# One reduction for two guard products in an attention and feed-forward kernel on eight cores

## The chip, the cores and the metric

The kernel runs on one Trainium2 chip, as the same program on 8 cores, each with its own 4 of the 32 sequences. The metric is the device time of one execution in microseconds, that of the slowest core. Each core has a TensorE (PE) for products, a VectorE (DVE), a ScalarE (ACT), a GpSimd (POOL), and a SyncE (SP), whose queue issues all DMAs here.

## The reference, cut to what matters

```python
x = x + xattn(layernorm(x), ctx, ctx)          # 8 heads of 64, sequences of 64 channels x 512 positions
x = x + ffn(layernorm(x))                      # two 512 x 512 layers, int8 fake quantization of rows and weights

def xattn(q, k, v):
    qh, kh, vh = Wq q, Wk k, Wv v              # per sequence, split in 8 heads
    qh = softmax(qh, over the 64 channels of a head) * 64 ** -0.5
    kh = softmax(kh, over the 512 positions)
    out = (kh vh^T)^T qh, heads joined         # a 64 x 64 context per head
    out = Wo out + bo
    return out / max(norm of out over channels, 1e-12) * g * 8

def ffn(h):
    h = layernorm(h) * gamma + beta
    h = gelu(fakequant(h) fakequant(w1)^T + b1)
    return fakequant(h) fakequant(w3)^T + b3   # scale of a row: its largest absolute value / 127
```

## The kernel before, in words

A core works through its 4 sequences (b = 0 to 3) one after the other, overlapped, and then through two groups (g = 0: sequences 0 and 1, g = 1: sequences 2 and 3) of the feed-forward part. Each engine has one queue, written out in full, and stands still while its next instruction waits for a semaphore.

- `guard(b, n)` (line 1062) is one product of 512 columns into one of the two banks of the PSUM tile A, in turn. n = 0 to 3 gives logits of keys, n = 4 to 7 of queries. It serves only for the maxima: `maximum(b, n)` on DVE (line 744) reduces that one bank, 512 elements of each row, to the negated maximum (n < 4) or the eight maxima of the heads. guard i waits for the maximum of guard i - 2, as one bank is refilled while the other is read.
- `k_row(b)` and `q_rows(b)` on PE turn the four maxima of keys or queries into rows, and ACT copies them beside the weights. `logits(b, n)` then makes two products into a bank of B, whose second subtracts the maximum, and ACT takes the exponent.
- `kv(b, j)` (line 1129, two product records each) sums keys times context in G, `m_rows(b)` (line 1141) multiplies by Wv and Wo, made into one in `a_products` (line 1275), DVE normalises (`m_sums`, `m_normalise`), and `attend(b, j)` (line 1159) gives the output of 128 positions, which DVE divides (`head_sums`, `divide`) and POOL adds over the heads (`halve`).
- The input's layer norm is done by small DVE steps: `input_stats`, `input_moments`, `rsqrt`, `input_shift`. `c_lo`, `q_lo` and `wk_lo` subtract rounded copies.
- The weights of the feed-forward part arrive as two transfers of 1024 KB. SP issues the first (line 249) behind 16 other loads and without a wait, and the second (line 255) when the context rows are used up. `weight_max(i, p)` on DVE (line 806) takes the largest value of rows; `weight_max(i, 0)` waits for the transfer.
- `keep_warm(stage, n)` (line 1258) issues n filling products of 512 columns, whose results nobody reads: 24 at the start, 3 in the head of the attention and 60 in the tail.
- In the tail each group goes through `ffn_transpose`, `ffn_bias` (a product with a diagonal, that opens the sum in PSUM), `ffn_matmul`, and DVE and ACT steps between. Group 1 works in two halves of 256 columns in the two banks of A.

The lines of PE that matter most for the steps below: line 1074 is a guard, 1112 and 1113 the logits of keys, 1115 and 1116 those of queries, 1129 kv, 1159 attend, 1220 `ffn_transpose`, 1238 `ffn_bias`, 1254 `ffn_matmul`, 1266 a filling product.

Of the kernel before, what the change touches and what calls it, by code (L numbers as in the profile page):

```python
# [28 lines left out]
P = 128  # L29
# [11 lines left out]
WARM_MATMULS = 11  # L41
# [12 lines left out]
    "warm", "magic", "neg_magic", "identb", "wk_lo0", "q_sel", "g8", "ident16",  # L54
# [24 lines left out]
def build(nc, x2, c2, ctxT, xg, wq2, wk2, wv, woT, bo, g2, rowsB, w1, w3, out):  # L79
# [14 lines left out]
    with ExitStack() as es:  # L94
# [172 lines left out]
        def _(pool):  # L267
# [93 lines left out]

            memset("ones_c0", cA[0][C:KK, :].bitcast(F32), 1.0)
            memset("ident", ident[:, :], 0.0)
            memset("M0", Mblk[0][:, :, :], 0.0)
            memset("nmk0", nmk[:, :, :, :], 0.0)
            memset("nmq0", nmq[:, :, :, :], 0.0)
            affine("ident1", ident, ALU.not_equal, 1.0, 0, [-1, P], 1)
            memset("ones_c3", cA[3][C:KK, :].bitcast(F32), 1.0)
            memset("hsel", hsel[:, :], 1.0)
            memset("ones_c2", cA[2][C:KK, :].bitcast(F32), 1.0)  # L370
            memset("M1", Mblk[1][:, :, :], 0.0)
            wk_lo1()
            memset("ones_c1", cA[1][C:KK, :].bitcast(F32), 1.0)
            wq_lo()
            affine("hsel1", hsel, ALU.is_ge, 0.0, C * GUARD, [1, HID], -C)
            memset("A1", Aext[C:KK, :, C:C + 1], 1.0)
            memset("A0", Aext[0:C, :, C:C + 1], 0.0)
            memset("M0a", Mblk[0][0:C, :, P:P + 1], 1.0)
            memset("M1a", Mblk[1][0:C, :, P:P + 1], 1.0)
            affine("hsel2", hsel, ALU.is_ge, 0.0, C - 1 - C * GUARD, [-1, HID], C)  # L380
            c_lo(1)
            memset("M0b", Mblk[0][C:P, :, P + 1:MW], 1.0)
            memset("A2", Aext[C:KK, 1:H, 0:C], 0.0)
            c_lo(2)
            q_n(1)
            memset("M1b", Mblk[1][C:P, :, P + 1:MW], 1.0)
            q_lo(1)
            q_n(2)
            c_lo(3)
            q_lo(2)  # L390
            halve(0, 0, 1)
            weight_rows(0, 0)
            halve(0, 0, 2)
            halve(0, 0, 3)
            weight_rows(0, 1)
            q_n(3)
            weight_rows(0, 2)
            weight_rows(0, 3)
            halve(0, 1, 1)
            halve(0, 1, 2)  # L400
            halve(0, 1, 3)
# [4 lines left out]
            first_bias_scaled()  # L406
            halve(1, 1, 1)
            halve(1, 1, 2)
            halve(1, 1, 3)
            weight_rows(1, 0)  # L410
# [4 lines left out]
            halve(2, 0, 2)  # L415
            weight_rows(1, 3)
            halve(2, 0, 3)
# [14 lines left out]
        def _(act):  # L432
# [122 lines left out]
            prep_c(0)  # L555
            c_again(0)
            wk_hi()
            wq_hi()
            c_again(1)
            k_row(0)  # L560
            prep_q(0)
            exp(0, 0)
            exp(0, 1)
            prep_c(1)
# [3 lines left out]
            prep_c(3)  # L568
            q_again(0)
            exp(0, 3)  # L570
            a_copy(1)
            q_rows(0)
            kv_copy(0)
# [5 lines left out]
            exp(0, 7)  # L579
            exp(1, 0)  # L580
            exp(1, 1)
            c_again(2)
# [4 lines left out]
            c_again(3)  # L587
            prep_q(2)
            q_again(2)
            exp(1, 4)  # L590
            scales_copy(0)
            kv_copy(1)
            exp(1, 5)
            k_row(2)
            exp(1, 6)
            exp(1, 7)
            prep_q(3)
            q_again(3)
            exp(2, 0)
            exp(2, 1)  # L600
            q_rows(2)
            exp(2, 2)
# [3 lines left out]
            kv_copy(2)  # L606
            inverses_copy(0)
            exp(2, 4)
            exp(2, 5)
            exp(2, 6)  # L610
            k_row(3)
# [3 lines left out]
            exp(3, 1)  # L615
            q_rows(3)
            exp(3, 2)
# [7 lines left out]
            weight_copy(0, 1)  # L625
            weight_copy(1, 0)
            diagonal(0, 0)
            first_round(0)
            square(2)
            transposed(0, 0, 0)  # L630
            transposed(0, 0, 1)
            square_last()
            weight_copy(1, 1)
            gelu_table()
            first_gelu()
            variance(1)
            scales_copy(1)
            first_round(1)
            diagonal(1, 0)
            inverses_copy(1)  # L640
            transposed(1, 0, 0)
            transposed(0, 1, 0)
            diagonal(0, 1)
            transposed(0, 1, 1)
# [6 lines left out]
        def _(dve):  # L651
# [92 lines left out]
            def maximum(b, n):  # L744
                i = 8 * b + n
                if i == 0:
                    dve.wait_ge(pool_done, max(pool_at("nmk0"), pool_at("nmq0")))
                dve.wait_ge(guard_t, i + 1)
                if n < 4:
                    ins = dve.tensor_reduce(nmk[:, b, n, GUARD:KK], guard_bank(i), AX, ALU.max, negate=True)  # L750
                else:
                    ins = dve.tensor_reduce(nmq[:, b, n - 4, GUARD:KQ], guard_bank(i).rearrange("p (h d) -> p h d", h=H), AX, ALU.max,  # L752
                                            negate=True)
                ins.then_inc(max_v, 1)
# [145 lines left out]
            c_lo0()  # L900
            wk_lo0()
            input_stats(0)
            maximum(0, 0)
            maximum(0, 1)
            input_moments(0)
            maximum(0, 2)
            maximum(0, 3)
            rsqrt("p0", "w", "seed", "s", "q1", "q2", "r", "y")
            input_shift("p0")
            q_n0()  # L910
            input_stats(1)
            q_lo0()
            q_sel()
            input_moments(1)
            rsqrt("p1", "w", "seed", "s")
            maximum(0, 4)
            input_stats(2)
            maximum(0, 5)
            maximum(0, 6)
            maximum(0, 7)  # L920
            rsqrt("p1", "q1")
            input_stats(3)
            maximum(1, 0)
            rsqrt("p1", "q2", "r", "y")
            maximum(1, 1)
            input_shift("p1")
            input_moments(2)
            maximum(1, 2)
            maximum(1, 3)
            input_moments(3)  # L930
            weight_max(0, 0)
            rsqrt("p2", "w")
            m_sums(0)
            m_normalise(0, 0)
            rsqrt("p2", "seed")
            maximum(1, 4)
            m_normalise(0, 1)
            rsqrt("p2", "sq")
            maximum(1, 5)
            rsqrt("p2", "s", "q1")  # L940
            weight_max(0, 1)
            head_sums(0, 0)
            rsqrt("p2", "q2")
            maximum(1, 6)
            divide(0, 0)
            g_scale()
            rsqrt("p2", "r", "y")
            maximum(1, 7)
            weight_max(0, 2)
            maximum(2, 0)  # L950
            weight_max(0, 3)
            input_shift("p2")
            weight_scale(0)
            maximum(2, 1)
            head_sums(0, 1)
            divide(0, 1)
            identity_copy("ident16", ident16)
# [518 lines left out]
```

## Time and profile before

| what | value |
|---|---|
| median of 3 runs | 96.21 us (96.14 to 96.47) |
| profiled execution, its own time | 96.2 us |
| its span, slowest core (core 2) | 94.5 us (cores 94.3 to 94.5) |
| outside the span | 1.7 us |
| granted TensorE clock, all cores | 1.00 |
| busy: PE, DVE, ACT, POOL | 90.9, 75.1, 57.3, 53.0 us |

Busy time says little of PE here, since filling products count as busy. The chain of waits in order of time says more: it shows which piece of work followed which without a gap. Three stretches are to be kept apart: the head up to about 11.5 us, in which inputs arrive; the attention up to 71.7 us; and the tail, in which the filling products are.

### The profile page before, as it was taken

The page shows a single profiled execution, that of the slowest core. Times are in us where ns is not written, and L with a number is a line of the kernel's source. Part 1 is how long each engine was busy: PE and PEld are TensorE (multiplying, and loading weights), DVE is VectorE, ACT ScalarE, POOL GpSimd, SP SyncE. Part 2 cuts the span into 40 slices and gives each one's busy share as a digit, 9 for nine tenths or more (in the row PEclk, how much of TensorE's full clock was granted, in tenths as well). Part 3 has the DMA queues.
Part 4 walks back from the last instruction along what each step waited for, and adds up shares of the span by engine and source line. Part 5 has one row for each costly group of instructions (what it writes and reads, how often), then busy time and mean ns, then how long its engine had stood idle before and what let it go on. Part 6 is the DMA issues. An engine that isn't in the chain of part 4 may idle for free.

```text
span 94.5 us, 1735 instructions; the slowest of 8 cores (94.3 to 94.5 us)
## 1 busy us (share of the span) xinstructions
PE 90.9 (96%) x559; PEld 59.6 (63%) x563; DVE 75.1 (79%) x221; ACT 57.3 (61%) x122; POOL 53.0 (56%) x72
## 2 busy tenths in 40 slices
PE   4976999999999999999999999999899999999998
PEld 1322574466854878877678777758897355665562
DVE  1099999989999689996965988789979889935940
ACT  5514399588746965955467785463769965476300
POOL 6899838426000898899675736789788100059100
DMA  0699996000000049993000000000000000000023
GB/s 21 189 170 276 204 327 260 0 0 7 3 0 0 0 121 358 297 243 104 0 0 0 0 7 0 0 0 0 0 0 3 0 7 0 0 0 0 0 111 111
DMA packets 2810, 6.66 MB, mean 71 GB/s; under 512 B 498, under 2 KB 1138, under 8 KB 2418
## 3 DMA queue, kind: packets, MB, share of 16 engines
q1 hardware_dynamic: 2802, 6.56, 24.6%
q8 instruction: 4, 0.07, 0.3%
q14 instruction: 4, 0.03, 0.2%
HBM read 6.04 MB, written 0.52 MB: 69 GB/s over the span
## 4 chain that ended last, share of the span: by engine, by line
PE 89%; POOL 4%; DVE 3%; ACT 1%; issue 1%; POOLq 0%
PE G L1129 15%; PE U L1159 14%; PE U L1266 14%; PE A L1074 8%; PE B L1112 4%; PE B L1115 4%; PE B L1113 4%; PE B L1116 4%; PE G L1141 3%; PE G L1266 3%; PE A L1254 2%; PE A L1238 2%; PE A L1159 2%; PE B L1254 2%; PE B L1238 2%; PE X L1173 1%
## 5 line engine op out<-in xcount | busy, mean ns | idle before, releaser
L1129 PE MATMUL G<-Ek,cT 128*65 128x512 f32 x32 | 16.3, 592 | 0.0
L1159 PEld LDWEIGHTS U<-Mblk,Eq 128*128 128x128 f32 x112 | 14.2, 190 | 2.6 <-issue 1.7
L1159 PE MATMUL U<-Mblk,Eq 128*128 128x130 f32 x112 | 15.2, 278 | 0.3 <-ACT Eq L486 0.3
L1266 PE MATMUL U<-warm 128*128 128x512 bf16 x59 | 15.2, 379 | 0.1
L486 ACT ACTIVATE Ek<-B 128x512 f32<-128x512 f32 x16 | 9.2, 592 | 6.9 <-PE B L1113 6.7
L750 DVE TENSOR_REDUCE nmk<-A 128x1 bf16<-128x512 f32 x16 | 10.8, 678 | 0.7 <-PE A L1074 0.5
L752 DVE TENSOR_REDUCE nmq<-A 128x8 bf16<-128x512 f32 x16 | 10.7, 681 | 0.3 <-PE A L1074 0.2
L486 ACT ACTIVATE Eq<-B 128x512 f32<-128x512 f32 x16 | 9.0, 590 | 3.0 <-PE B L1116 2.7
L1266 PEld LDWEIGHTS U<-warm 128*128 128x128 bf16 x63 | 6.0, 98 | 6.6 <-issue 1.7
L784 DVE TENSOR_TENSOR V<-U,rs 128x512 f32<-128x512 f32 x14 | 9.6, 686 | 0.3
L1074 PE MATMUL A<-cS,wkS 128*128 128x512 f32 x16 | 8.4, 545 | 1.4 <-DVE nmk L750 0.7
L318 POOL TENSOR_TENSOR t<-V 128x512 f32<-128x512 f32 x6 | 8.0, 1335 | 3.0 <-DVE V L784 2.9
L1266 PE MATMUL G<-warm 128*128 128x512 bf16 x24 | 7.8, 469 | 1.3 <-DVE magic L898 1.3
L305 POOL TENSOR_SCALAR qn<-x_rows,ry_p,nmr 64x512 f32<-64x512 f32 x3 | 2.3, 764 | 11.2 <-DVE nmr L742 8.0
L360 POOL TENSOR_TENSOR xr<-xr,Ek 128x512 f32<-128x512 f32 x2 | 2.5, 1274 | 10.2 <-ACT Ek L506 10.2
L1115 PE MATMUL B<-qS,wqS 128*128 128x512 f32 x16 | 8.1, 506 | 0.0
L1112 PE MATMUL B<-wkS,cS 128*128 128x512 f32 x16 | 7.9, 492 | 0.0
L1074 PE MATMUL A<-wqS,qS 128*128 128x512 f32 x16 | 7.5, 473 | 0.0
L777 DVE RECIPROCAL rs<-U 128x8 f32<-128x8 f32 x14 | 2.9, 204 | 5.0 <-PE U L1159 4.8
L1116 PE MATMUL B<-qA,wqA 72*128 72x512 f32 x16 | 6.4, 398 | 0.0
L1113 PE MATMUL B<-wkA,cA 65*128 65x512 f32 x16 | 6.3, 397 | 0.0
L1074 PEld LDWEIGHTS A<-cS,wkS 128*128 128x128 f32 x16 | 3.0, 189 | 4.3 <-DVE nmk L750 1.2
(175 smaller groups left out, 200.3 us busy)
## 6 DMA issues: line engine op xcount, KB each, us to landing
fw_raw<-w SPq DMA_DIRECT2D x1, 1024.0 KB, 7.1
c_rows<-w SPq DMA_DIRECT2D x1, 1024.0 KB, 5.5
ffn_rows<-rowsB SPq DMA_DIRECT2D x1, 1024.0 KB, 9.7
c_rows<-c SPq DMA_DIRECT2D x4, 128.0 KB, 5.4
x_rows<-x SPq DMA_DIRECT2D x4, 128.0 KB, 5.3
xr<-xg SPq DMA_DIRECT2D x2, 256.0 KB, 6.0
cT<-ctxT SPq DMA_DIRECT2D x1, 390.0 KB, 6.2
wk_raw<-wk SPq DMA_DIRECT2D x1, 256.0 KB, 3.0
```

What stands on the lines that cost most here:

```text
L486: act.activation(dst, B[n % 2][:, :], ACT.Exp).then_inc(exp_a, 1)
L750: ins = dve.tensor_reduce(nmk[:, b, n, GUARD:KK], guard_bank(i), AX, ALU.max, negate=True)
L752: ins = dve.tensor_reduce(nmq[:, b, n - 4, GUARD:KQ], guard_bank(i).rearrange("p (h d) -> p h d", h=H), AX, ALU.max, negate=True)
L784: dve.tensor_tensor(V[j // 2][:, j % 2, :, :].rearrange("p (q h) c -> p q h c", q=NP), u_buffer(b, j)[:, :].rearrange("p (q s) -> p q s", ...
L1074: pe.matmul(guard_bank(i), lhsT, rhs, start=True, stop=True).then_inc(guard_t, 1)
L1112: pe.matmul(bank, cS[b][:, cols], wkS[:, :], start=True, stop=False)
L1113: last = pe.matmul(bank, cA[b][:, cols], wkA[b % 2][:, :], start=False, stop=True)
L1115: pe.matmul(bank, wqS[:, cols], qS[b][:, :], start=True, stop=False)
L1116: last = pe.matmul(bank, wqA[:, cols], qA[b][:, :], start=False, stop=True)
L1129: last = pe.matmul(G[0:KK, :], cT[:, b, j, :], Ek[b % 2][:, j, :], start=j == 0, stop=j == NJ - 1)
L1159: last = pe.matmul(bank[:, q * UW:q * UW + MW], Eq[b][:, q, j * P:(j + 1) * P], Mblk[b % 2][:, q, :], start=True, stop=True)
L1266: pe.matmul(bank[:, 0:512], warm[:, 0:P], warm[:, :], start=True, stop=True)
```

## The change

Guards are issued in pairs. Only the first of a pair waits, and `maxima(b, n)` reduces both banks of A (1024 elements of each row) in one instruction, so that 32 reductions become 16, and the next pair waits for it. `ffn_bias` and `ffn_matmul` do one half per call. Beside that the queues of PE, DVE, ACT and POOL are put in another order in many places. SP's queue is the same. The numbers of filling products are the same in all (24, 3 and 60), in other places.

```diff
+            def maxima(b, n):
                 i = 8 * b + n
-                dve.wait_ge(guard_t, i + 1)
+                dve.wait_ge(guard_t, i + 2)
                 if n < 4:
-                    ins = dve.tensor_reduce(nmk[:, b, n, GUARD:KK], guard_bank(i), AX, ALU.max, negate=True)
+                    ins = dve.tensor_reduce(nmk[:, b, n:n + 2, GUARD], A[:, :].rearrange("p (t s) -> p t s", t=2), AX, ALU.max, negate=True)
...
             def guard(b, n):
-                if i >= 2:
-                    pe.wait_ge(max_v, i - 1)
+                if i >= 2 and n % 2 == 0:
+                    pe.wait_ge(max_v, i // 2)
...
# DVE's queue, head
             identity_copy("identb")
             c_lo0()
+            input_stats(0)
+            input_moments(0)
+            rsqrt("p0", "w")
+            maxima(0, 0)
+            rsqrt("p0", "seed", "s", "q1", "q2", "r", "y")
+            maxima(0, 2)
+            input_shift("p0")
             wk_lo0()
...
             q_n0()
+            q_lo0()
             input_stats(1)
+            input_moments(1)
+            maxima(0, 4)
+            rsqrt("p1", "w")
+            input_stats(2)
+            rsqrt("p1", "seed")
+            weight_max(0, 0)
+            maxima(0, 6)
+            rsqrt("p1", "s")
+            input_stats(3)
             q_sel()
+            maxima(1, 0)
+            rsqrt("p1", "q1", "q2", "r", "y")
             input_moments(2)
+            input_shift("p1")
+            maxima(1, 2)
             input_moments(3)
+            weight_max(0, 1)
             m_sums(0)
             m_normalise(0, 0)
+            weight_max(0, 2)
             m_normalise(0, 1)
+            weight_max(0, 3)
+            rsqrt("p2", "w")
+            maxima(1, 4)
...
# ACT's queue, head
             wq_hi()
-            c_again(1)
+            prep_q(0)
             k_row(0)
-            prep_q(0)
+            prep_c(1)
...
# POOL's queue, head
+            memset("nmk0", nmk[:, :, :, :], 0.0)
+            memset("ident", ident[:, :], 0.0)
+            affine("ident1", ident, ALU.not_equal, 1.0, 0, [-1, P], 1)
...
+            c_lo(1)
             memset("M1a", Mblk[1][0:C, :, P:P + 1], 1.0)
+            wq_lo()
             affine("hsel2", hsel, ALU.is_ge, 0.0, C - 1 - C * GUARD, [-1, HID], C)
+            q_n(1)
+            q_lo(1)
+            memset("ones_c3", cA[3][C:KK, :].bitcast(F32), 1.0)
             c_lo(2)
+            c_lo(3)
+            halve(0, 0, 1)
...
# PE's queue, head
             guard(0, 1)
+            keep_warm("start", 6)
+            guard(0, 2)
+            guard(0, 3)
+            keep_warm("start", 6)
+            k_row(0)
             keep_warm("start", 2)
+            a_products()
             logits(0, 0)
+            guard(0, 4)
+            guard(0, 5)
             logits(0, 1)
             logits(0, 2)
             kv(0, 0)
+            logits(0, 3)
+            guard(0, 6)
+            guard(0, 7)
             kv(0, 1)
             kv(0, 2)
             guard(1, 0)
+            guard(1, 1)
             q_rows(0)
             kv(0, 3)
+            keep_warm("head", 1)
             logits(0, 4)
             guard(1, 2)
+            guard(1, 3)
             keep_warm("head", 1)
             logits(0, 5)
             logits(0, 6)
             m_rows(0)
             k_row(1)
+            logits(0, 7)
             keep_warm("head", 1)
             guard(1, 4)
+            logits(1, 0)
             guard(1, 5)
             logits(1, 1)
             attend(0, 0)
             kv(1, 0)
+            guard(1, 6)
             guard(1, 7)
...
# PE's queue, tail, from the residual of group 1
             residual_transpose(1)
+            keep_warm("tail", 7)
             weight_scales(1)
+            keep_warm("tail", 11)
+            ffn_transpose(0, 1, 0)
+            keep_warm("tail", 3)
             weight_inverses(1)
+            keep_warm("tail", 5)
             ffn_transpose(1, 0, 0)
             ffn_transpose(1, 0, 1)
+            ffn_bias(1, 0, 0)
+            ffn_bias(1, 0, 1)
+            ffn_matmul(1, 0, 0)
+            ffn_matmul(1, 0, 1)
+            ffn_bias(0, 1, 0)
+            keep_warm("tail", 2)
+            ffn_matmul(0, 1, 0)
+            keep_warm("tail", 3)
+            ffn_transpose(1, 1, 0)
+            ffn_bias(1, 1, 0)
+            ffn_transpose(1, 1, 1)
+            ffn_bias(1, 1, 1)
+            keep_warm("tail", 1)
+            ffn_matmul(1, 1, 0)
+            ffn_matmul(1, 1, 1)
+            keep_warm("tail", 13)
```

In the kernel before, DVE reached `weight_max(0, 0)` behind `maximum(1, 3)`, and ACT's copy `k_row(0)` stood ahead of `prep_q(0)`; now `prep_q(0)` is first. In the kernel before, PE's tail had 10, 9, 1 and 6 filling products from `residual_transpose(1)` to `ffn_transpose(1, 0, 0)`, and 1, 3, 2 and 1 from there to `ffn_matmul(1, 1)`.

## Rows read from the trace of the kernel before

**Rows 1.** The page: busy time by engine, and shares of the chain that ended last.

```profile
PE 90.9 (96%) x559; PEld 59.6 (63%) x563; DVE 75.1 (79%) x221; ACT 57.3 (61%) x122; POOL 53.0 (56%) x72
...
PE 89%; POOL 4%; DVE 3%; ACT 1%; issue 1%; POOLq 0%
```

**Rows 2.** The chain in order of time, attention: start us, us, what.

```profile
11.56 0.33 PE B L1112
...
12.60 0.89 PE U L1275 x16
...
18.14 0.23 PE A L1074
...
18.59 0.86 PE G L1129 x2
...
20.40 0.47 PE B L1115
...
40.53 1.08 PE U L1159 x8
...
66.90 1.13 PE U L1159 x8
```

**Rows 3.** DMA issues of core 2: size, us from issue to landing.

```profile
fw_raw<-w SPq DMA_DIRECT2D x1, 1024.0 KB, 7.1
```

**Rows 4.** The same line for core 5, the latest of the eight.

```profile
fw_raw<-w SPq DMA_DIRECT2D x1, 1024.0 KB, 7.6
```

**Rows 5.** Timeline, head, core 2: start us, us, engine, line, operation, idle before.

```profile
2.04 0.47 SPq L235 DMA_DIRECT2D x_rows<-x  x1
...
6.26 0.68 DVE L701 TENSOR_TENSOR wkA<-wk_raw,wkS 64x512 fp32r<-64x512 f32 x1
...
6.87 0.68 DVE L731 BATCH_NORM_STATS2 pst<-x_rows 64x6 f32<-64x512 f32 x1
...
9.75 0.43 SPq L249 DMA_DIRECT2D fw_raw<-w  x1
...
10.02 0.14 DVE L676 TENSOR_SCALAR rw_p<-pmv 64x1 f32<-64x1 f32 x1
...
10.73 0.59 ACT L475 ACTIVATE wkA<-X 1x512 fp32r<-1x512 f32 x1 [1.17 <-PE X L1083]
...
11.36 0.15 DVE L696 SCALAR_TENSOR_TENSOR ry_p<-rv_p,rt_p 64x1 f32<-64x1 f32 x1
...
11.62 0.53 DVE L722 TENSOR_SCALAR qn<-x_rows,pmv,ry_p 64x512 f32<-64x512 f32 x1
...
22.08 0.65 DVE L809 TENSOR_REDUCE fw_am<-fw_raw 128x1 f32<-128x512 f32 x1
```

**Rows 6.** Line 235 (the first x): the time of its transfer.

```profile
DMA to landing us min/median/max: 3.5/3.5/3.5
```

**Rows 7.** Groups by shape: count, busy us, mean ns of one, idle before.

```profile
L750 DVE TENSOR_REDUCE nmk<-A 128x1 bf16<-128x512 f32 x16 | 10.8, 678 | 0.7 <-PE A L1074 0.5
...
L861 DVE TENSOR_REDUCE top<-x_rows 128x1 f32<-128x256 f32 x2 | 0.8, 420 | 0.1
```

**Rows 8.** The chain in order of time, tail.

```profile
84.00 0.11 PE G L1220 x2
...
84.22 0.92 PE A L1238 x4
85.14 0.22 PE U L1266
85.36 0.87 PE A L1254 x8
```

**Rows 9.** Timeline: rounding of group 1, and the first filling products.

```profile
1.27 4.32 PE L1266 MATMUL G<-warm 128*128 128x512 bf16 x11 [1.27 <-DVE magic L898]
...
8.20 0.50 PE L1074 MATMUL A<-cS,wkS 128*128 128x512 f32 x1 [0.73 <-DVE nmk L750]
...
82.70 0.62 DVE L882 TENSOR_SCALAR z<-z,inv 128x256 f32<-128x256 f32 x2
```

More of the change, by code:

```diff
@@ L958, in _ @@
-            maximum(2, 2)
-            maximum(2, 3)
+            maxima(1, 6)
+            rsqrt("p2", "seed", "sq")
+            identity_copy("ident16", ident16)
+            rsqrt("p2", "s")
+            weight_scale(0)
+            rsqrt("p2", "q1")
+            head_sums(0, 1)
+            rsqrt("p2", "q2", "r", "y")
+            divide(0, 1)
+            input_shift("p2")
+            maxima(2, 0)
+            weight_max(1, 0)
             weight_inverse(0)
             head_sums(0, 2)
-            maximum(2, 4)
+            weight_max(1, 1)
@@ L963, in _ @@
             divide(0, 2)
+            maxima(2, 2)
             m_sums(1)
-            maximum(2, 5)
             m_normalise(1, 0)
-            maximum(2, 6)
-            maximum(2, 7)
+            m_normalise(1, 1)
+            maxima(2, 4)
             head_sums(0, 3)
-            m_normalise(1, 1)
             divide(0, 3)
-            maximum(3, 0)
-            weight_max(1, 0)
-            weight_max(1, 1)
+            maxima(2, 6)
             head_sums(1, 0)
             divide(1, 0)
-            maximum(3, 1)
+            maxima(3, 0)
@@ L993, in _ @@
             m_sums(2)
+            rsqrt("n0", "q2")
             m_normalise(2, 0)
             m_normalise(2, 1)
-            maximum(3, 6)
-            maximum(3, 7)
-            rsqrt("n0", "q2")
-            weight_scale(1)
             rsqrt("n0", "r")
+            maxima(3, 6)
             head_sums(2, 0)
+            rsqrt("n1", "seed")
+            g_scale()
+            rsqrt("n1", "sq", "s")
             divide(2, 0)
-            rsqrt("n1", "seed", "sq", "s")
+            weight_inverse(1)
@@ L1222, in ffn_transpose, with ffn_bias @@
                 last.then_inc(hT_t[g], 1)
-            def ffn_bias(g, i):
+            def ffn_bias(g, i, half):
                 if i == 0:
@@ L1356, in _ @@
             logits(2, 2)
+            guard(3, 0)
+            logits(2, 3)
+            guard(3, 1)
+            q_rows(2)
+            attend(1, 1)
+            kv(2, 1)
             guard(3, 2)
-            kv(2, 1)
-            attend(1, 1)
+            guard(3, 3)
+            weight_transposes(0, 0)
             kv(2, 2)
-            guard(3, 3)
-            logits(2, 3)
-            weight_transposes(0, 0)
             attend(1, 2)
+            weight_inverses(0)
             kv(2, 3)
             logits(2, 4)
-            weight_inverses(0)
-            attend(1, 3)
             guard(3, 4)
             logits(2, 5)
+            k_row(3)
+            attend(1, 3)
+            guard(3, 5)
             logits(2, 6)
-            guard(3, 5)
-            k_row(3)
+            logits(2, 7)
             m_rows(2)
-            logits(2, 7)
+            logits(3, 0)
+            logits(3, 1)
             guard(3, 6)
-            logits(3, 0)
             guard(3, 7)
-            logits(3, 1)
+            logits(3, 2)
             attend(2, 0)
+            kv(3, 0)
             q_rows(3)
-            kv(3, 0)
-            logits(3, 2)
             kv(3, 1)
```

297 lines of the change are left out of this document (100 added, 197 removed), and 12 rows, old and new, of the table POOL_STEPS.

## The prediction

> **What bounds the kernel now.** I read the page's shares first, then the chain in order of time, then the stretches the change touches in the timeline. The chain ends on PE for 89% of the span while DVE is busy 79% [rows 1], so fewer DVE instructions are worth nothing by themselves. From the first logits at 11.56 to the end of the attention the chain is one product after another on PE [rows 2]; what shows as a gap is small: a product of 0.24 that takes 0.47 at 20.40, an attend of 0.89 that takes 1.08 at 40.53. The reader is to see that PE has next to no slack there: work that PE gets later is paid in full, and a wait taken away is worth its own length at most. In the tail the chain is PE again, but with filling products in it, so there their number sets the time as long as data come sooner.
>
> **The reduction itself.** One bank of 512 takes 678 ns, and 256 elements take 420 [rows 7]: about 1.0 ns for each further element, so 1024 cost 0.68 + 0.53 = 1.21 us. The bounds are 1.06 (no fixed part) and 1.36 (nothing saved). I take 1.21, as the slope comes from the same operation. DVE saves 16 x (2 x 0.68 - 1.21) = 2.4 us by durations, beside PE's chain: counted as 0. The price is that A is no longer refilled while it is read: the next pair waits for 1.21 us of DVE plus whatever stands ahead of it on DVE.
>
> **Head, to the logits.** On DVE the first x lands at 2.04 + 3.5 = 5.54 [rows 5, 6]; its statistics (0.68), aggregate and first step (some 0.5 with handovers) bring the first maxima to about 6.75 and its end to 8.0. POOL, whose identity came late before, now makes it third, so it no longer holds that up. Seven small steps took 10.02 to 11.51 [rows 5]; the six left take 1.1 to 1.35, the second maxima 1.21: 10.3 to 10.6. Behind it stand the shift (0.15) and `wk_lo0` (0.68), and then ACT's copy of the row (0.59), for which `prep_q(0)` is now no delay of its own: logits(0, 0) at 11.9 to 12.3, against 11.56. PE does `a_products` (0.89 [rows 2]) in that wait, where it lay between logits before. Up to `guard(1, 0)` PE needed 18.14 - 11.56 = 6.58, and now 6.58 - 0.89 = 5.69: it gets there at about 17.8, if nothing else stops it.
>
> **The wait that is added.** `weight_max(0, 0)` moves from behind `maximum(1, 3)`, where it ran at 22.08 [rows 5] on data long there, to a place between `maxima(0, 4)` and `maxima(0, 6)`. On DVE, from 11.3: `q_n0` 0.53, `q_lo0`, statistics and aggregate 0.68 + 0.68 + 0.25, maxima 1.21, a step 0.15, statistics 0.68, a step 0.15: it is reached at 15.6 to 16. Its transfer is issued at 9.75 [rows 5], nothing in SP's queue is changed, and it lands 7.1 later on core 2 [rows 3] and 7.6 later on core 5 [rows 4]: 16.85 to 17.35. So DVE stands about 1 us, and `maxima(0, 6)` stands behind it, on which `guard(1, 0)` and `q_rows(0)` wait. The sum: 17.35 + 0.05 + 0.65 (the weight's maximum [rows 5]) + 1.21 + 0.05 = 19.3 for `guard(1, 0)` on the slowest core, 18.8 on core 2, whatever the rest of the head does. Before it stood at 18.14 [rows 2]. Equal work lies before and behind it in both queues, so PE is **1.2 us late** here (0.6 to 1.2 by the core), and has no slack to make it good.
>
> **Later pairs.** From the end of `maxima(0, 6)` DVE needs a step 0.3, statistics 0.68, `q_sel` about 0.4, maxima 1.21 = 2.6 until `guard(1, 2)` may go; PE has two guards 0.46, q_rows 0.22, kv 0.86, a filling product 0.22, logits 0.47 = 2.23: a wait of 0.35. From the end of `maxima(1, 2)` DVE has three weight maxima (3 x 0.65), two normalisations and small steps (about 1.4) and maxima 1.21 = 4.55 until `guard(1, 6)`; PE has about 4.2: 0.35 again. A third of that size may come where DVE's small steps gather ahead of `residual_transpose(0)`. Against that the waits of before may vanish (0.23 + 0.19 [rows 2]). Bounds: -0.4 to +1.1; I take +0.45, near the middle, as no row shows a pair.
>
> **Tail.** From the residual transposes of group 1 to `ffn_transpose(1, 0, 0)`, at 84.00 [rows 8], there were 10 + 9 + 1 + 6 = 26 filling products and now 7 + 11 + 3 + 5 = 26; ahead of the residual 15 and 15. PE reaches that point equally late, and the data are there: both roundings ended at 82.70 + 0.62 = 83.32 [rows 9], a cover of 0.7. From there on 1 + 3 + 2 + 1 = 7 become 2 + 3 + 1 = 6: the one between bias and product of group 1 (0.22 at 85.14 [rows 8]) is gone: **-0.22**. The halves of the bias cost the same products, and placing a half between the last transposes fills at most a wait of 0.2: 0 to -0.2, taken as 0. ACT's copy `inverses_copy(1)` now lies ahead of `diagonal(1, 0)`, by my sum 0.1 before PE asks for it; if that cover is gone it costs some tenths.
>
> **Other moves**, at 0: on POOL `c_lo(1)` waits for ACT, with `wq_lo` and `hsel2` behind it (about 16.5), but `q_sel` and `logits(0, 4)`, which want them, come after 19.8. `c_lo(3)` comes before the head sums, so SP's second weight transfer, which waits for it, starts sooner, and with it its `weight_max`, which also moved forward.
>
> **The sum.** 96.2 (span 94.5 and 1.7 around it; the median of the runs is the same) + 1.2 + 0.45 - 0.22 = **97.6 us**, slower by 1.4%. Its own range: 96.5 (early landing and low bound of the later pairs) to 98.6.
>
> **Rivals.**
> 1. The transfer is there when DVE asks, at 15.6 to 16. Then `maxima(0, 6)` ends near 17.6, PE is not held at `guard(1, 0)` and passes it at 17.8, 0.34 sooner than before; later pairs +0.25 (the first is shorter), tail -0.22: **95.9**, faster. It decides at a landing of about 16. Against it: issue plus duration gives 16.85 on core 2 and 17.35 on core 5 [rows 3 to 5]. The Trainium skill, page "DMA: Bandwidth & Descriptors", section "Anatomy of one DMA — SWDGE (gpsimd) path", fits a transfer as 2.0 us plus its bytes at 436 GB/s; an estimate by that is 4.4 us for 1 MiB, a landing at 14.2 and so this rival's time. Rows 3 and 4 show 7.1 and 7.6 for this very issue, behind 16 others, so the trace disagrees. Chance 0.12.
> 2. The late start is absorbed: early landing on all cores, no later waits, and the old ones gone: 96.2 + 0.6 - 0.2 - 0.4 = **96.2**. For it: DVE is less loaded. Against it: PE has 0.4 of waits to give. Chance 0.09.
> 3. PE's clock falls to its lower level in the new gap of 1 to 1.5 us. Gaps of 0.73 did no harm [rows 9], longer ones are not shown. The price by the start, where 11 filling products took 4.32 [rows 9] instead of 11 x 0.22: 1.9 more, **99.5**. Chance 0.04.
> 4. A reduction over two banks takes 1.36 and the pairs wait at many places, 0.15 each at some eight of the sixteen: 97.6 + 1.2 = **98.8**. Chance 0.07.
>
> **How the numbers follow.** The forecast has 0.68. Differences under 0.3% (0.29 us) can't be told from no change here. Faster: 0.09 of rival 1 and 0.01 of rival 2, 0.10. Same: the rest of rival 1 and most of rival 2, 0.10. Slower: 0.80. The range, 95.8 to 98.7, takes in rivals 1 and 2 and the bounds of the later pairs, and leaves rivals 3 and most of 4 out.
>
> **What would show it.** In the changed kernel's timeline DVE idles before line L809's first instruction until the transfer lands near 17, and PE idles about 1 us or more before the ninth guard. The two-bank reduction's mean is 1.2 us. The end of the attention comes 1.2 to 1.7 us later than before, and the tail from there is 0.2 shorter. If PE passes the ninth guard by 18.1, the main term is wrong; if it is late there and the attention still ends on time, the claim that PE has no slack is.

## The result, and the profile after

The changed kernel takes **99.17 us** (median of 6, 98.46 to 99.70) against 96.23 for the kernel before on the same chip: a ratio of 1.030 (95% interval 1.0256 to 1.0341). The forecast was 97.6, its range ended at 98.7. The profiled execution took 98.92 us with a span of 97.2 on the slowest core, core 3; the cores lie between 95.3 and 97.2, where all eight lay at 94.3 to 94.5 before. (In some executions below a core's clock was lowered; ratios leave most such executions out, medians hold all.)

The page of the changed kernel, core 3, against [rows 1, 3, 4, 7]: busy time, chain shares, the reductions, the two weight transfers (the last figure of those two is us from issue to landing).

```profile
PE 92.1 (95%) x563; PEld 58.9 (61%) x563; DVE 73.2 (75%) x205; ACT 57.8 (59%) x122; POOL 52.6 (54%) x72
...
PE 54%; DMA 14%; issue 9%; SPq 8%; DVE 7%; POOL 5%; POOLq 0%
...
L751 DVE TENSOR_REDUCE nmk<-A 128x2 bf16<-128x1024 f32 x8 | 9.8, 1223 | 1.8 <-PE A L1061 1.7
L753 DVE TENSOR_REDUCE nmq<-A 128x16 bf16<-128x1024 f32 x8 | 9.8, 1222 | 1.7 <-PE A L1061 1.6
...
fw_raw<-w SPq DMA_DIRECT2D x1, 1024.0 KB, 7.8
c_rows<-w SPq DMA_DIRECT2D x1, 1024.0 KB, 7.5
```

A two-bank reduction costs 1.22 us, and DVE is 1.9 us less busy. But the chain, 89% PE before, now has 14% DMA in it. Where, the timeline of core 3 shows:

```profile
10.15 0.82 ACT L455 ACTIVATE qS<-x_rows,nmr,ry_p 64x512 fp32r<-64x512 f32 x1 [1.20 <-DVE nmr L742]
11.00 0.59 ACT L475 ACTIVATE wkA<-X 1x512 fp32r<-1x512 f32 x1
...
11.89 0.93 PE L1259 MATMUL U<-wo_raw,wv_raw 64*64 64x64 f32 x16 [0.86 <-DMA wo_raw<-woT]
12.76 0.50 PE L1099 MATMUL B<-wkS,cS 128*128 128x512 f32 x1
...
17.52 0.69 DVE L810 TENSOR_REDUCE fw_am<-fw_raw 128x1 f32<-128x512 f32 x1 [1.62 <-DMA fw_raw<-w]
18.13 1.22 DVE L753 TENSOR_REDUCE nmq<-A 128x16 bf16<-128x1024 f32 x1
19.40 0.74 PE L1061 MATMUL A<-cS,wkS 128*128 128x512 f32 x2 [0.98 <-DVE nmq L753]
19.97 0.22 PE L1077 MATMUL X<-identb,nmq 128*72 128x128 bf16 x1
...
25.52 2.65 POOL L296 TENSOR_TENSOR cS<-c_rows,cS 64x512 fp32r<-64x512 f32 x2
...
35.80 0.69 DVE L810 TENSOR_REDUCE fw_am<-c_rows 128x1 f32<-128x512 f32 x1 [1.57 <-DMA c_rows<-w]
...
37.73 1.22 DVE L751 TENSOR_REDUCE nmk<-A 128x2 bf16<-128x1024 f32 x1
39.01 0.72 PE L1061 MATMUL A<-wqS,qS 128*128 128x512 f32 x2 [0.75 <-DVE nmk L751]
```

Three waits for weights: PE for the output weight at 11.89, DVE for the first weight of the feed-forward part until 17.52 and for the second until 35.80. Behind each of DVE's two waits stands a reduction, and behind that the next pair on PE. DVE waits for the first weight on all eight cores (1.25 to 1.80), for the second on cores 1, 3, 4 and 6 (1.09 to 1.57). The chain in order of time, core 3, against [rows 2, 8] (start us, us, what):

```profile
28.23 7.54 DMA c_rows<-w
...
69.87 1.13 PE U L1146 x8
...
87.02 0.11 PE G L1207 x2
...
88.17 0.87 PE A L1238 x8
...
91.95 0.51 PE A L1224 x2
...
93.28 0.87 PE A L1238 x8
```

`attend(3, 0)` stands 2.97 later than before (66.90), the first transposes of group 1 3.02 (84.00), its first product 2.81 (85.36). So the loss lies ahead of 69.87, and the tail gives 0.2 back.

One table serves all that follows. A span is cut at two products of PE's timeline: the first of `logits(0, 0)` and the first of `attend(3, 0)`. Ranges are over the eight cores of one profiled execution (two for the kernel before), us. In the kernels marked *, `a_products` (0.89 [rows 2]) lies ahead of the first cut, so that 55.49 compares with 54.60 there and a start at 11.42 with 12.31.

| kernel | start of logits(0, 0) | to attend(3, 0) | to the end of the span |
|---|---|---|---|
| before, and again (e0) | 11.41 to 11.44 | 55.45 to 55.54 | 27.43 to 27.58 |
| changed * | 12.19 to 12.76 | 55.77 to 57.11 | 27.32 to 27.34 |
| e1 * | 11.88 to 13.76 | 55.83 to 56.27 | 27.32 to 27.37 |
| e2 * | 12.04 to 13.53 | 55.85 to 59.12 | 27.32 to 27.34 |
| e3 * | 12.02 to 13.19 | 55.85 to 55.89 | 27.33 to 27.35 |
| e4 | 11.42 to 11.61 | 56.57 to 57.71 | 27.41 to 27.64 |
| e8 * | 12.15 to 13.90 | 54.72 to 54.79 | 27.32 to 27.34 |
| e11 * | 11.64 to 12.93 | 54.72 to 54.78 | 27.32 to 27.34 |
| e9 | 11.46 to 12.23 | 55.71 to 55.81 | 27.32 to 27.34 |
| e15 | 11.46 to 12.06 | 55.74 to 56.32 | 27.32 to 27.34 |
| e10 | 10.86 to 13.72 | 56.83 to 56.87 | 27.33 to 27.35 |
| e13 | 10.75 to 11.58 | 56.71 to 59.94 | 27.32 to 27.33 |
| e16 | 10.67 to 11.97 | 56.72 to 56.77 | 27.32 to 27.33 |
| e7 | 11.41 to 11.43 | 55.46 to 55.50 | 27.36 to 27.41 |
| e17 | 11.42 to 11.43 | 55.45 to 55.50 | 26.81 to 26.94 |

### The profile page after: what moved, and what is told of

It reads as the page before. It is cut to its first block, busy times and chain, and to the rows that moved or that the text cites. A ratio compares the mean times of both kernels' runs of the same rounds, so it can differ in the third digit from the quotient of the medians.

```text
span 97.2 us, 1725 instructions; the slowest of 8 cores (95.3 to 97.2 us)
## 1 busy us (share of the span) xinstructions
PE 92.1 (95%) x563; PEld 58.9 (61%) x563; DVE 73.2 (75%) x205; ACT 57.8 (59%) x122; POOL 52.6 (54%) x72
## 4 chain that ended last, share of the span: by engine, by line
PE 54%; DMA 14%; issue 9%; SPq 8%; DVE 7%; POOL 5%; POOLq 0%
PE U L1250 13%; PE U L1146 10%; DMA c_rows<-w 8%; DMA fw_raw<-w 6%; PE G L1116 6%; PE A L1061 3%; POOL cS L296 3%; PE B L1099 2%; PE A L1224 2%; PE B L1100 2%; PE A L1146 2%; PE A L1238 2%; PE B L1238 2%; PE B L1224 2%; DVE V L785 1%
## 5 line engine op out<-in xcount | busy, mean ns | idle before, releaser
L1250 PE MATMUL U<-warm 128*128 128x512 bf16 x63 | 15.9, 379 | 0.0
L751 DVE TENSOR_REDUCE nmk<-A 128x2 bf16<-128x1024 f32 x8 | 9.8, 1223 | 1.8 <-PE A L1061 1.7
L753 DVE TENSOR_REDUCE nmq<-A 128x16 bf16<-128x1024 f32 x8 | 9.8, 1222 | 1.7 <-PE A L1061 1.6
L1061 PE MATMUL A<-cS,wkS 128*128 128x512 f32 x16 | 6.8, 494 | 1.5 <-DVE nmq L753 1.0
L1061 PE MATMUL A<-wqS,qS 128*128 128x512 f32 x16 | 6.1, 440 | 0.7 <-DVE nmk L751 0.7
```

The source lines that it names most:

```text
L751: ins = dve.tensor_reduce(nmk[:, b, n:n + 2, GUARD], A[:, :].rearrange("p (t s) -> p t s", t=2), AX, ALU.max, negate=True)
L753: ins = dve.tensor_reduce(nmq[:, b, n - 4:n - 2, GUARD:KQ], A[:, :].rearrange("p (t h d) -> p t h d", t=2, h=H), AX, ALU.max, negate=True)
L1061: pe.matmul(guard_bank(i), lhsT, rhs, start=True, stop=True).then_inc(guard_t, 1)
L1250: pe.matmul(bank[:, 0:512], warm[:, 0:P], warm[:, :], start=True, stop=True)
```

## The experiments

Theory W: the loss is that weights are asked for before they are there. Rival P: pairs leave PE without a second buffer, at many places. Edits are to the queues named.

**e1, e2, e3: move the maxima of the weights back.**

```diff
# e1: DVE's queue of the changed kernel (e2: the same for the second weight; e3: both)
-            weight_max(0, 0)
             maxima(0, 6)
...
+            weight_max(0, 0)
             weight_max(0, 1)
...
# e2
-            weight_max(1, 0)
...
-            weight_max(1, 1)
...
             divide(1, 0)
+            weight_max(1, 0)
+            weight_max(1, 1)
             maxima(3, 0)
```

> The changed kernel with weight_max(0, 0) put back, to just ahead of weight_max(0, 1); nothing else. Theory of two waits (VectorE stands for the first weight transfer before maxima(0, 6), and for the second before maxima(2, 2)): the ninth guard comes at about 18.0 instead of 19.4, the second wait of 1.0 to 1.6 us stays, since the issue of the second transfer moves forward with everything else: 97.9 us (97.6 to 98.3). Rival, the lost second buffer (the pairs themselves cost the time, the transfers would only fill gaps that are there anyway): 98.8 to 99.2.

> The changed kernel with weight_max(1, 0) and weight_max(1, 1) put back to just ahead of maxima(3, 0); nothing else. Theory of two waits: the first wait stays, so the ninth guard still comes at about 19.3, the second wait is gone and maxima(2, 2) comes 1.0 to 1.6 us sooner on the cores whose transfer landed late: 97.6 us (97.3 to 98.0), and the spans of the cores lie within 0.6 us of each other instead of 1.9. Rival, the pairs: 98.8 to 99.2.

> Both moves together. Theory of two waits: no wait of VectorE for a weight transfer is left; 96.0 us (95.7 to 96.5), so 3 us below the changed kernel, and what is left over or under 96.2 is the price or gain of all the rest. Rival, the pairs: 97.5 or more.

Measured: e1 98.71 us (ratio 1.0213, 1.0176 to 1.0251), e2 98.63 (1.0231, 1.0207 to 1.0255), e3 98.42 (1.0203, 1.0177 to 1.0230). All three missed W's figures, e3 by 2.4 us, and e3's time is one that P had named (97.5 or more); by the times alone P stands better here. The table says where the time went. In e2 the middle stretch is down to 55.85 to 56.50 (and 59.12 on core 1, whose clock fell): the second wait is gone, the first is there. In e3 the middle stretch is the same on all cores, so no wait that differs by core is left in it, but it is still 1.1 longer than in e8 below. The timeline of e1, core 3, shows a cost of my own making: all the first weight's maxima ahead of one reduction (the last two of the four stand here).

```profile
23.33 0.67 DVE L810 TENSOR_REDUCE fw_am<-fw_raw 128x1 f32<-128x512 f32 x1
...
24.49 0.69 DVE L810 TENSOR_REDUCE fw_am<-fw_raw 128x1 f32<-128x512 f32 x1
...
26.09 1.23 DVE L753 TENSOR_REDUCE nmq<-A 128x16 bf16<-128x1024 f32 x1
```

PE waits 0.83 for the pair behind the reduction at 26.09. The rest of e3's loss is its start.

**e4: the first wait alone, in the kernel before.**

```diff
# DVE's queue of the kernel before
             maximum(0, 5)
+            weight_max(0, 0)
             maximum(0, 6)
...
-            weight_max(0, 0)
```

> The kernel before with one line moved: weight_max(0, 0) stands between maximum(0, 5) and maximum(0, 6), about where the change puts it. Theory of waits: VectorE stands until 16.85 to 17.35, then 0.65 and 0.68 for maximum(0, 6), so the ninth guard comes at 18.2 to 18.7 instead of 18.14, and maximum(0, 7), on which q_rows(0) waits, 0.7 later still: 96.9 us (96.5 to 97.3). If PE has slack that takes it up: 96.2.

Measured 98.33 (1.0194, 1.0167 to 1.0222). Timeline of core 0:

```profile
18.53 0.69 DVE L809 TENSOR_REDUCE fw_am<-fw_raw 128x1 f32<-128x512 f32 x1 [1.84 <-DMA fw_raw<-w]
19.14 1.27 DVE L752 TENSOR_REDUCE nmq<-A 128x8 bf16<-128x512 f32 x2
```

One instruction moved, no pair anywhere: 1.1 to 2.2 us by the core. The mechanism is W's; the size was missed since the transfer landed 7.5 to 8.8 after issue, against 7.0 to 7.6 in the profile that the expectation was made from.

**e0, e8, e9, e11: the waits taken away without a new obstacle.** e0 is the kernel before. e8 spreads the maxima, e9 moves `a_products` back too, e11 keeps every queue's order and takes DVE's need of the data away (the maxima are of another weight, and POOL, which rounds the weights later, waits for the transfers).

```diff
# e8: DVE's queue of the changed kernel (the second weight as in e2)
             input_moments(3)
+            weight_max(0, 0)
             m_sums(0)
             m_normalise(0, 0)
+            weight_max(0, 1)
             m_normalise(0, 1)
+            weight_max(0, 2)
             rsqrt("p2", "w")
...
             maxima(1, 6)
+            weight_max(0, 3)
# e9: as e8, PE's queue (ScalarE's a_copy(1) behind q_again(0))
-            a_products()
             logits(0, 0)
...
             logits(0, 1)
+            a_products()
             logits(0, 2)
# e11: weight_max of the changed kernel
-                if p == 0:
-                    dve.wait_ge(w_in[i], 16)
-                dve.tensor_reduce(fw_am[:, i, p:p + 1], fw_raw[i][:, p, :], AX, ALU.max,
+                dve.tensor_reduce(fw_am[:, i, p:p + 1], wk_raw[:, :], AX, ALU.max,
```

> The kernel before itself, for its transfers on the same chip as the next three. Its time stays at 96.2 to 96.6 whatever the landings are, since it asks for every weight late. Both theories (W: the loss of the changed kernel is its earlier demands on three weight transfers; P: the loss is that pairs of guards leave PE without a second buffer) expect the same here; it gives the landing of the first weight of the feed-forward part (7.0 to 8.5 us after issue by the earlier runs) and of the output weight (4.6 to 7.5).

> The changed kernel with the maxima of the first weight of the feed-forward part behind the layer norm of sequence 3 and between the normalisations, not four in a row, and those of the second weight behind the second division of sequence 1. VectorE then waits for no weight transfer. W: what is left is the wait of a_products for the output weight, logits(0, 0) at 12.5 to 13.3 against 11.56 less 0.89 of moved work: 0.1 to 0.9 lost, and the filling product gained: 96.2 + 0.5 - 0.2 = 96.5 to 97.2. P: pairs cost their waits at many places, 98.4 or more, as in the run with both moved back.

> As the run before it, and a_products stands behind logits(0, 1) again (ScalarE's copy of its result behind q_again(0)), so that no engine asks for a weight earlier than in the kernel before. W: no wait for a transfer is left; 96.2 - 0.2 for the filling product - 0 to 0.5 for DVE's lighter load = 95.9 (95.5 to 96.4). P: 98 or more.

> The changed kernel with every queue in its own order; weight_max takes its maxima of the keys' weight, which is long there, instead of the two weights of the feed-forward part, so VectorE waits for neither of their transfers (POOL, which rounds the weights later, waits instead). The scales of the weights in the output are therefore of other data. W: of the 2.9 lost, the two waits go (1.2 to 1.6 each on the slow cores), the wait of a_products for the output weight stays: 96.7 (96.2 to 97.3). P: 98.5 or more, as the pairs and the order are untouched.

Measured: e0 96.22, with landings of 7.2 to 8.2 us for the first weight and 5.4 to 7.7 for the second, as late as in the changed kernel. e11 98.16 (96.78 to 100.73; the profiled execution 96.78; ratio 1.0104, 1.0069 to 1.0138). e8 97.79 (1.0115, 1.0069 to 1.0161) and e9 97.37 (1.0135, 1.0088 to 1.0181) lie between W's figures (96.5 to 97.2, and 95.9) and P's (98.4 and 98 or more). Timeline of e11, core 3 (its lines are one off):

```profile
12.06 0.93 PE L1258 MATMUL U<-wo_raw,wv_raw 64*64 64x64 f32 x16 [1.10 <-DMA wo_raw<-woT]
12.93 0.50 PE L1098 MATMUL B<-wkS,cS 128*128 128x512 f32 x1
...
18.22 0.87 PE L1060 MATMUL A<-cS,wkS 128*128 128x512 f32 x2
18.93 0.39 PE L1076 MATMUL X<-identb,nmq 128*72 128x128 bf16 x4
```

`guard(1, 0)` no longer waits. From the first logits on, e11 and e8 are as fast as the kernel before to 0.2 us on every core, and they are so with every pair in place: **P falls**, for the order of the changed kernel. What both still lose lies ahead of the first logits. e9 loses 0.2 to 0.3 in the middle stretch as well (55.71 to 55.81 against 55.49). That start was 11.41 to 11.44 on all sixteen cores of both profiles of the kernel before, and now differs by core. Timelines of the kernel before (e0, core 7) and of e9 (core 7):

```profile
4.89 0.63 DVE L710 CAST identb<-ident 128x128 bf16<-128x128 f32 x1 [3.66 <-POOL ident L275]
...
10.74 0.59 ACT L475 ACTIVATE wkA<-X 1x512 fp32r<-1x512 f32 x1 [1.20 <-PE X L1083]
```

```profile
2.60 0.57 DVE L710 CAST identb<-ident 128x128 bf16<-128x128 f32 x1 [1.37 <-POOL ident L275]
...
6.32 0.69 DVE L731 BATCH_NORM_STATS2 pst<-x_rows 64x6 f32<-64x512 f32 x1 [1.49 <-DMA x_rows<-x]
...
10.71 0.81 ACT L455 ACTIVATE qS<-x_rows,nmr,ry_p 64x512 fp32r<-64x512 f32 x1 [2.11 <-DVE nmr L742]
11.54 0.59 ACT L475 ACTIVATE wkA<-X 1x512 fp32r<-1x512 f32 x1
...
12.23 0.47 PE L1099 MATMUL B<-wkS,cS 128*128 128x512 f32 x1 [0.65 <-issue]
```

Before, DVE stood until 4.89 for POOL's identity and found its data there. Now it has the identity at 2.60 and stands until 6.32 for x (5.53 on core 1, whose logits start at 11.46), and the row's copy stands behind `prep_q(0)` on ACT.

The start can be read off the landings in the same traces. In e9 it is 5.95 behind the landing of x on every core, to 0.01 (landings 5.51 to 6.29). In the changed kernel it is 1.00 behind the landing of the output weight on cores 1, 3, 5, 6 and 7 (on core 3 11.76), and 6.1 behind that of x on cores 0 and 4; on core 2, where neither fits, the keys' weight landed later than on the others (5.86). The two latest starts are of another kind: on core 0 of e8 (13.90) and core 4 of e1 (13.76) the first six filling products behind the guards took 2.78, against 1.47 elsewhere, so PE ran at about half its rate there, though the granted clock of the stretch reads 1.00.

**e5, e7, e10, e13: pairs alone, the filling product alone, the head.**

```diff
# e5: the kernel before with maxima and paired waits of guard as in the change, each in the place of the odd one
-            maximum(0, 0)
-            maximum(0, 1)
+            maxima(0, 0)
...
# e7: PE's queue of the kernel before
             ffn_bias(1, 0)
-            keep_warm("tail", 1)
             ffn_matmul(1, 0)
# e10: e9, DVE's queue (ACT: k_row(0) ahead of prep_q(0))
             c_lo0()
+            wk_lo0()
+            maxima(0, 0)
             input_stats(0)
...
# e13: e10 with maximum(b, n), maximum(b, n + 1) for each maxima(b, n), guard waiting as before
```

> The kernel before with the pairs alone: one reduction over both banks at the place of the second, the second guard of a pair without a wait, every queue otherwise in its old order. The order of before was made for two banks in turn, with filling products between two guards of a pair in the head. W (demands on transfers make the loss, pairs in a fitting order cost 0.2 to 0.3): here the head loses about 1 (guard, two filling products, guard, then one reduction of 1.22 where the first of two ran beside the second guard), and the attention up to 1.5 where the second guard of a pair stands far behind the first: 97.2 to 98.7, with no wait for a transfer. P (pairs cost more than the transfers): above 98.7.

> The kernel before with one edit: the filling product between group 1's first bias product and its first product is moved to the end of the tail. Both theories: 0.22 less, 96.0 (95.8 to 96.2). If the data come only then, nothing.

> The run with the weights' maxima spread and a_products back, and the head of two queues as in the kernel before: on VectorE the first statistics behind wk_lo0 and the first maxima, on ScalarE the copy of the keys' maxima ahead of prep_q(0). No engine then asks for the first x, or any weight, earlier than in the kernel before. W: logits(0, 0) at 10.5 to 11.4 on all cores, where it stood at 11.5 to 12.2 in the run that this one starts from; pairs +0.25, filling product -0.22: 96.1 (95.8 to 96.5). P, or another cause in the order of the attention: 97 or more.

> As the run before it, but with two reductions of one bank each at the place of each two-bank one, and each guard waiting for the maximum two before it, as in the kernel before. It prices the pairs by themselves in an order made for them. W: pairs cost 0.2 to 0.3, so 95.9 (95.5 to 96.3) and within 0.5 of the run before it; P: more than 1 below the run before it.

Measured: e5 **108.76** (1.1273, 1.1197 to 1.1349). That is on P's side (above 98.7), and ten above W's figure; a size like that no theory had. Its groups (the last field is idle time before, with what ended most of it):

```profile
L751 DVE TENSOR_REDUCE nmk<-A 128x2 bf16<-128x1024 f32 x8 | 9.8, 1227 | 5.8 <-PE A L1059 5.8
L1059 PE MATMUL A<-cS,wkS 128*128 128x512 f32 x16 | 8.7, 566 | 5.1 <-DVE nmk L751 3.8
L753 DVE TENSOR_REDUCE nmq<-A 128x16 bf16<-128x1024 f32 x8 | 9.8, 1223 | 5.1 <-PE A L1059 5.1
```

In the old order the second guard of a pair stands far behind the first, DVE waits 10.9 us for second guards, and PE then for DVE. So in the old order the pairs do cost their waits, as P says. In these runs they are cheap only where both guards stand side by side.

e7: 96.12 against 96.31 (0.9988, 0.9958 to 1.0018); spans 94.3 on all cores, where they were 94.3 to 94.5. On core 2 the last product begins 0.21 sooner in the chain (90.19 against 90.40), as expected. But the filling product now stands behind it, and the chain on PE ends at 94.03, where it ended at 94.02 before; and the interval doesn't exclude that nothing is gained.

e10: 97.94 (1.0142, 1.0094 to 1.0190), where W had 96.1: no gain over e9. Logits start at 10.86 to 11.29 on six cores, as expected, but PE then waits 0.85 for `guard(0, 4)`, whose queries come behind: the middle stretch is 1.1 longer. The exchange on ACT moved the wait; and two cores started at 12.29 and 13.72, where the guards waited for the keys' weight until 6.87 and 7.07, and on the second the clock fell too.

e13: 100.27 (1.0415, 1.0355 to 1.0475), with the pairs gone, where W had 95.9. Windows of its core 0 (stretch, its length, PE busy, granted clock, DMA share, GB/s), behind a gap of 0.86 at 11.7 to 12.5:

```profile
12.00:14.00 2.00, 1.46 (x4) 0.73 1.02 280
14.00:16.00 2.00, 2.00 (x18) 0.50 0.98 401
16.00:18.00 2.00, 2.00 (x5) 0.50 0.07 29
18.00:20.00 2.00, 2.00 (x6) 0.56 0.00 0
20.00:22.00 2.00, 2.00 (x7) 1.00 0.00 0
```

The clock fell to its lower level for some six us on this core: what rival 3 of the prediction describes. It fell on five cores in all. On cores 1, 2 and 7, with the same gap, it did not, and there the middle stretch is 56.71 to 56.75, that of e10 to 0.1. So in one order single reductions and pairs cost the same.

**e14, e15, e16, e17: what was left open.**

```diff
# e15: e9, where c_in and cin are the context's (DVE's q_n0 and ACT's prep_q wait for x themselves)
-                dve.bn_stats(pst[:, b, :], xin[b][0:C, :]).then_inc(stats_v, 1)
+                dve.bn_stats(pst[:, b, :], (xin if b else cin)[b][0:C, :]).then_inc(stats_v, 1)
# e16: e13, PE's queue
             logits(0, 0)
+            keep_warm("start", 4)
             guard(0, 4)
# e14: PE's tail of the kernel before; e17: the same, with 12 at the end as before
             ffn_transpose(0, 1, 0)
-            keep_warm("tail", 6)
+            keep_warm("tail", 4)
...
             ffn_bias(1, 0)
-            keep_warm("tail", 1)
...
-            keep_warm("tail", 3)
+            keep_warm("tail", 1)
             ffn_matmul(0, 1)
-            keep_warm("tail", 2)
...
             ffn_bias(1, 1)
-            keep_warm("tail", 1)
             ffn_matmul(1, 1)
-            keep_warm("tail", 12)
+            keep_warm("tail", 20)
```

> The kernel before with eight filling products of the tail moved to its end: two of the six ahead of group 1's first transposes, the one ahead of its first product, two of the three ahead of group 0's second product, both behind it, and the one ahead of the last product. If PE's queue sets the tail at all these places: 8 x 0.22 = 1.8 less, 94.5. If the data of the steps between come little sooner than PE, as the cover of 0.7 at the first place and the steps of VectorE and ScalarE between the products suggest: 95.3 to 96.0. If only the place of the first term counts: 96.05.

> The run with the weights' maxima spread and a_products back, with the statistics of sequence 0 taken of the context's row, which is there sooner, instead of x (its layer norm in the output is therefore of other data); x itself is waited for where it is normalised. If the first x sets the head: logits(0, 0) at 10.8 to 11.5 on the cores where the keys' weight is early, and the time 96.2 to 96.7 against 97.4. If the keys' weight or the clock sets it: logits(0, 0) still up to 12 and more on single cores, 97.2 to 97.6.

> The run with single reductions in the changed order, with four filling products between logits(0, 0) and guard(0, 4), where PE stood 0.86 us. If the granted clock fell because of that gap: it stays at 1.00 on all cores, and the time is that of the run with pairs in the same order without a fall, 97.6 to 98.0, against 100.3. If the single reductions make it slow in this order: 100 again.

> The run with eight filling products moved, but the eight are left out instead of standing at the end, which has its twelve as before. In that run the first transposes of group 1's second layer waited 0.93 for VectorE and still stood 0.45 earlier than before, and the last product began 0.66 earlier (89.77 against 90.43). If the trailing products alone made it slow: 96.2 - 0.66 = 95.55 (95.3 to 95.9). If the chain behind the last product doesn't follow it: 96.2.

e15: 97.09 (1.0094, 1.0080 to 1.0108) against 97.37, not the 96.2 to 96.7 of x alone. Logits still start up to 12.06; on core 3 the first reduction now waits 0.59 for the guards, which wait for the keys' weight:

```profile
6.74 1.23 DVE L753 TENSOR_REDUCE nmk<-A 128x2 bf16<-128x1024 f32 x1 [0.59 <-PE A L1063]
```

So behind x the keys' weight stands: on five cores (0, 1, 3, 4, 6) the start is 6.52 to 6.53 behind its landing (5.11 to 5.54).

e16: 98.55 (1.0216, 1.0182 to 1.0250) against e13's 100.27. In its profile the clock is 1.00 on all cores, the middle stretch 56.72 to 56.77. Windows of core 0:

```profile
14.00:16.00 2.00, 2.00 (x21) 1.00 1.01 387
16.00:18.00 2.00, 2.00 (x8) 1.00 0.13 53
```

So the single reductions alone don't lower the clock; the gap is needed. But the gap alone did not do it either: in e10's profile, with pairs in the same order, PE stood 0.85 to 0.87 at this place on all eight cores, and the clock behind it stayed at 1.00. What tips it stays open. The time is above the expected 97.6 to 98.0, in part because core 5 started at 11.97; its span of 96.1 with the usual 1.7 would give 97.8, and in this execution 2.5 lay outside the spans.

e14: 97.37 (1.0138, 1.0100 to 1.0176), slower, where a gain to 94.5 or 95.3 to 96.0 was expected. Its last product starts earlier, but the 20 filling products behind it outlast everything. e17, without them: **95.58 us** (median of 12), ratio 0.994 (0.9913 to 0.9967), faster than both kernels. Timeline of e17, core 2:

```profile
88.47 0.27 PE L1220 MATMUL G<-ident,x_rows 128*128 128x128 f16 x2 [0.92 <-DVE x_rows L882]
...
89.80 1.04 PE L1254 MATMUL A<-wT,hT 128*128 128x256 bf16 x8
```

Of 8 x 0.22 it keeps 0.6, as DVE is then late by 0.92 at one place.

## Why the prediction was wrong

**Reading of the bound**: right. PE had no slack in the attention; each wait arrived at the end in full: core 3's middle stretch is 57.11 - 54.78 = 2.33 longer than e11's, and the two waits below are 1.21 and 1.12.

**Reduction**: 1.21 predicted, 1.22 measured, worth nothing by itself, as said.

**First transfer**: right in mechanism and place. `weight_max(0, 0)` started at 17.52 (17.35 predicted for the latest core), `guard(1, 0)` stood at 19.40 (19.3). Against e11, from the first logits to `q_rows(0)`, core 3 needs 19.97 - 12.76 = 7.21 instead of 18.93 - 12.93 = 6.00: 1.21 us. On every core `guard(1, 0)` stands 1.89 to 1.90 behind the landing, whatever the start of the logits, as the prediction said; its own sum for this was 1.96. That the landing itself came so near is luck: in e4 the same transfer landed at up to 18.51. Rival 1, the transfer there in time, did not occur; nor did rival 2.

**Other moves at 0: the step that failed.** The prediction saw that SP's second transfer starts sooner "and with it its `weight_max`, which also moved forward", and counted the two as cancelling. They had to be put on the clock like the first. In the kernel before, core 2, the timeline has the issue and the first maxima of the second weight, and the page the time from issue to landing:

```profile
33.15 0.33 SPq L255 DMA_DIRECT2D c_rows<-w  x1
```

```profile
40.85 1.27 DVE L809 TENSOR_REDUCE fw_am<-c_rows 128x1 f32<-128x512 f32 x2
```

```profile
c_rows<-w SPq DMA_DIRECT2D x1, 1024.0 KB, 5.5
```

There the data lay ready 2.2 before DVE asked. The issue moved from 33.15 on core 2 to 28.23 on core 3, by 4.9, held up there by POOL, whose `c_lo(2)` and `c_lo(3)` run at 25.52. But `weight_max(1, 0)` moved by 6.6, from 40.85 to where DVE was free at 34.2, and 28.23 + 7.5 = 35.8: a wait of 1.57. By the rows above, from `q_rows(0)` to `attend(3, 0)` core 3 needs 69.87 - 19.97 = 49.90, e11 67.71 - 18.93 = 48.78: 1.12 us, at 0 in the sum. So the term was 1.1 on the slowest core, not 0. The transfer's duration in the trace of before (5.5 to 7.1 by core) was there to be read; with 7.1 the landing is at 35.3, a wait of about 1.1 (an estimate).

**Head**: 11.9 to 12.3 was predicted for the first logits; 12.19 to 12.76 came. `a_products` "in that wait" was taken as free without regard to its own transfer: on core 3 PE waited 0.86 for the output weight. In the trace of before that weight landed at 9.98 to 11.25, so part of this too is the chance of one execution. "`prep_q(0)` is now no delay of its own" was wrong too: on core 3 the keys' row was there at 10.6 (10.21 + 0.38) and its copy began at 11.00, when `prep_q(0)` had ended; but the output weight was later still.

**Later pairs**: +0.45 taken, of a range that began at -0.4. Measured in e8 and e11: 54.74 against 54.60, +0.14. **Tail**: -0.22 predicted. By the chain 0.21 is gained up to the first product and 0.09 more from the last transposes to the end of the last product (91.84 to 94.15, 2.31, against 89.03 to 91.43, 2.40). But the filling product that was taken out stands at the end now, as in e7, and gives 0.22 back. By the table the tail is 0.1 to 0.3 shorter.

The sum for core 3 by the table: start +0.45, middle 57.11 - 54.60 = +2.51 (first wait 1.21, second 1.12, pairs and order 0.14, the rest rounding), tail about -0.15: +2.8, and its span is 97.2 against 94.4. The start and the first wait are not two losses that could be saved one by one: `guard(1, 0)` hangs on the landing, so with the start 0.45 sooner it would have stood at 19.40 all the same. The forecast had these two as one, 1.2 late at 19.3; against 18.14 it came 1.26 late. What the forecast lacks of the profiled execution, 98.92 - 97.6 = 1.3, is thus in the main the second wait. Rival 4 fell with the reduction's 1.22. **Rival 3** had 0.04 and was priced by another gap; in the profiled execution the clock stayed at 1.00, with gaps of 0.86 and 0.98, but one of the other five lists 0.983 on a core. Chance has a part in the size as well: the predicted wait came from landings of one execution, and the slowest of eight cores takes the worst of them.

## What to carry to other kernels

When a step that reads a load is moved ahead, write issue, landing and first demand of every load it touches on one time line, with the worst landing seen on any core, and again after the first delay has shifted the queues. A queue that asks late loses nothing by it: the kernel before kept its 96.2 to 96.4 us, in the median of every comparison, through all these landings, while each version that asked early took the worst of eight. Reorder and merge are to be priced together: the same merge cost 0.1 us in one order (e10 against e13, middle stretch) and 12 in another (e5).

## What the runs showed of the hardware

Landings of one and the same transfer differ between the two cores of a pair. DMA issues of the changed kernel, cores 0 and 1, where SP issued at 27.31 and 27.79:

```profile
c_rows<-w SPq DMA_DIRECT2D x1, 1024.0 KB, 4.8
```

```profile
c_rows<-w SPq DMA_DIRECT2D x1, 1024.0 KB, 7.1
```

In all four pairs (0 and 1, 2 and 3, 4 and 5, 6 and 7) the core that asked first, by 0.09 to 0.48 us on its own span's time, had 4.8 to 5.5 us, the other 7.1 to 7.5. This takes the spans of two cores to begin together, which no run shows directly. Over the 18 profiled executions there are 72 such pairs: in all 41 whose cores asked 0.14 us or more apart, the first had its data in less time (4.8 to 6.4 us, the second 6.4 to 8.6); of the 31 that asked closer together, in 12. So it is the order of asking that tells, where there is one. The Trainium skill, page "HBM Reference", section "Specifications (TRN2)", says that the two cores of a pair share the bandwidth and get about 358 GB/s each when both stream; an estimate by that, with the fixed 2.0 us of the Trainium skill, page "DMA: Bandwidth & Descriptors", section "Anatomy of one DMA — SWDGE (gpsimd) path" (fitted there to transfers that GpSimd issues; here SP does), is 4.9 for both. In the changed kernel the first of each pair is near it, the second is not.

A gap in PE does not always lower the clock: 0.98 in the changed kernel's profile did not, 0.85 to 0.87 in e10 did not on any of eight cores, 0.85 to 0.87 in e13 did on five of eight, and in e2's profile a gap of 1.87 on core 1 was followed by windows at 0.80 and 0.50.
